# Own places for every tile's results, and a memset between the GpSimd sends

## What was changed

The results, the row numbers (`dest`) and the gates have a place for each of the 71 tiles instead of 8; the results lie in `pT`, the buffer of the attention weights. `take_dest` on DVE no longer waits for an earlier send. The result sends are counted on eight semaphores, one for each batch whose load needs the tile. POOL has a new step `pause`: a memset of a scratch of 128 partitions by 400 float32, which waits for the memset before it; there are six in each iteration of the full list, and seven, seven and eighteen in the three draining ones.

```diff
@@ ORDER["POOL"]: the full iterations
-        ... f_t1 f_send0 f_send1 f_send2 f_send3 f_send4 f_send5 a_rrstd f_send6 f_send7
+        ... f_t1 f_send0 pause f_send1 pause f_send2 pause f_send3 pause f_send4 pause f_send5 a_rrstd
+        f_send6 pause f_send7
@@ TRAIL_ORDER, DRAIN_ORDER: a pause between all sends
@@ LAST_ORDER["POOL"]
-        tile tile tile tile tile tile f_rs f_t0 f_t1 tile tile tile tile f_send0 f_send1 f_send2 tile f_send3 f_send4
-        tile f_send5 f_send6 tile f_send7 tile tile tile tile tile tile tile tile tile tile tile tile
+        tile tile tile tile tile tile f_rs f_t0 f_t1 tile tile tile tile pause f_send0 pause f_send1 pause tile
+        pause f_send2 pause f_send3 pause tile pause f_send4 pause f_send5 pause tile pause f_send6 pause f_send7
+        pause tile pause tile pause tile pause tile pause tile pause tile pause tile tile tile tile tile tile
@@
+PAUSE, PAUSES = 400, 6
+def end_of(n):
+    return next(b for b in range(NB) if n < tiles_before_end_of(b))
@@
-            [[BUFS, ROW], [2, D], [BUFS], [NE], [NE], [2, EARLY_PAD], [2, LATE_PAD]])
+            [[BUFS, ROW], [2, D], [TILES], [NE], [NE], [2, EARLY_PAD], [2, LATE_PAD]])
-        [y_rows] = carve(k_rows[:, :, :, :, :].rearrange("p t h s d -> p (t h s d)").bitcast(F32), [[BUFS, D]])
+        [y_rows] = carve(pT[:, :, :, :].rearrange("p a s w -> p (a s w)"), [[TILES, D]])
-        dest = sb("dest", [P, BUFS], U32)
+        dest = sb("dest", [P, TILES], U32)
+        pause = sb("pause", [P, PAUSE])
@@ load_results (SP)
-                    for i in range(BUFS):
-                        sp.wait_ge(y_out[i], 16 * len(range(i, tiles_before_end_of(b), BUFS)))
+                    for i in range(b + 1):
+                        wait(sp, y_out[i], 16 * len(range(tiles_before_end_of(i - 1), tiles_before_end_of(i))))
@@ body (POOL)
+                    if step == "pause":
+                        held(pool, paused, PAUSES * f.n + pauses[0])
+                        pool.memset(pause[:, :], 0.0).then_inc(paused, 1)
+                        pauses[0] += 1
@@ send_result (POOL)
-                                            bass.IndirectOffsetOnAxis(ap=dest[:, tile.buf:tile.buf + 1], axis=0),
-                                            y_rows[:, tile.buf, :], None).then_inc(y_out[tile.buf], 16)
+                                            bass.IndirectOffsetOnAxis(ap=dest[:, tile.n:tile.n + 1], axis=0),
+                                            y_rows[:, tile.n, :], None).then_inc(y_out[end_of(tile.n)], 16)
@@ take_dest, result (DVE): tile.n in place of tile.buf in gate_col, dest and y_rows, and
-                wait(dve, y_out[tile.buf], 16 * tile.turn)
```

More of the change, by code:

```diff
@@ L85 @@
     "POOL": """
-        p_x1 a_rstd p_rstd p_rs a_ropeq a_ropek p_rope p_cut f_rs f_t0 p_slots f_t1 f_send0 f_send1 f_send2
-        f_send3 f_send4 f_send5 a_rrstd f_send6 f_send7""",
+        p_x1 a_rstd p_rstd p_rs a_ropeq a_ropek p_rope p_cut f_rs f_t0 p_slots f_t1 f_send0 pause f_send1 pause f_send2
+        pause f_send3 pause f_send4 pause f_send5 a_rrstd f_send6 pause f_send7""",
     "SP": """
@@ L174 @@
     "POOL": """
-        p_x1 p_rstd p_rs p_rope p_cut f_rs f_t0 p_slots f_t1 f_send0 f_send1 f_send2 f_send3 f_send4 f_send5
-        f_send6 f_send7""",
+        p_x1 p_rstd p_rs p_rope p_cut f_rs f_t0 p_slots f_t1 f_send0 pause f_send1 pause f_send2 pause f_send3
+        pause f_send4 pause f_send5 pause f_send6 f_send7""",
     "SP": """
@@ L198 @@
     "POOL": """
-        f_rs f_t0 f_t1 f_send0 f_send1 f_send2 f_send3 f_send4 f_send5 f_send6 f_send7""",
+        f_rs f_t0 f_t1 f_send0 pause f_send1 pause f_send2 pause f_send3 pause f_send4 pause f_send5 pause
+        f_send6 f_send7""",
     "SP": """
@@ L217 @@
     "POOL": """
-        tile tile tile tile tile tile f_rs f_t0 f_t1 tile tile tile tile f_send0 f_send1 f_send2 tile f_send3 f_send4
-        tile f_send5 f_send6 tile f_send7 tile tile tile tile tile tile tile tile tile tile tile tile""",
+        tile tile tile tile tile tile f_rs f_t0 f_t1 tile tile tile tile pause f_send0 pause f_send1 pause tile
+        pause f_send2 pause f_send3 pause tile pause f_send4 pause f_send5 pause tile pause f_send6 pause f_send7
+        pause tile pause tile pause tile pause tile pause tile pause tile pause tile tile tile tile tile tile""",
     "SP": """
@@ L229, in steps @@
 def steps(stages, engine):
-    return [s for s in LISTS.get(stages, ORDER)[engine].split() if s[0] in stages or s[:4] in ("warm", "tile", "plan")]
+    return [s for s in LISTS.get(stages, ORDER)[engine].split() if s[0] in stages or s[:4] in ("warm", "tile", "plan", "paus")]
 def is_max(job):
@@ L280, in tiles_before_end_of @@
 def tiles_before_end_of(b):
-    return EARLY + NE if b < SOON - 1 else NE * (b + 1) + NE - 1
+    return 0 if b < 0 else EARLY + NE if b < SOON - 1 else NE * (b + 1) + NE - 1
+def end_of(n):
+    return next(b for b in range(NB) if n < tiles_before_end_of(b))
 def due(n, lag):
@@ L539, in program @@
         sent = sem("sent")
+        paused = sem("paused")
         tables_done = sem("tables_done")
@@ L547, in program @@
         x_in = [sem(f"x_in{i}") for i in range(BUFS)]
-        y_out = [sem(f"y_out{i}") for i in range(BUFS)]
+        y_out = [sem(f"y_out{i}") for i in range(NB)]
         xT_full, xT_free, h_full, e_silu, hid_done, hT_full, hT_free, y_full, y_free, dest_done = (
@@ L1276, in body @@
             def body(stages, a, p, m, f, ring):
+                pauses = [0]
                 for step in steps(stages, "POOL"):
-                    if step == "tile":
+                    if step == "pause":
+                        held(pool, paused, PAUSES * f.n + pauses[0])
+                        pool.memset(pause[:, :], 0.0).then_inc(paused, 1)
+                        pauses[0] += 1
+                    elif step == "tile":
                         tile_step(next(early), body_of_step)
@@ L1721, in take_dest @@
                 dve.wait_ge(x_in[tile.buf], 16 * (tile.turn + 1))
-                wait(dve, y_out[tile.buf], 16 * tile.turn)
-                dve.tensor_copy(gate_col[:, tile.buf:tile.buf + 1], x_rows[:, tile.buf, D + 1:D + 2])
-                dve.tensor_copy(dest[:, tile.buf:tile.buf + 1], x_rows[:, tile.buf, D:D + 1]).then_inc(dest_done, 1)
+                dve.tensor_copy(gate_col[:, tile.n:tile.n + 1], x_rows[:, tile.buf, D + 1:D + 2])
+                dve.tensor_copy(dest[:, tile.n:tile.n + 1], x_rows[:, tile.buf, D:D + 1]).then_inc(dest_done, 1)
             def gated(tile):
@@ L1733, in result @@
                 dve.wait_ge(y_full, tile.n + (E_CREDIT + 1))
-                dve.tensor_scalar(y_rows[:, tile.buf, :], y_bank(tile),
-                                  gate_col[:, tile.buf:tile.buf + 1], None, ALU.mult).then_inc(y_free, 1)
+                dve.tensor_scalar(y_rows[:, tile.n, :], y_bank(tile),
+                                  gate_col[:, tile.n:tile.n + 1], None, ALU.mult).then_inc(y_free, 1)
             stats = ((a_st, a_mv, a_ve, a_rstd, a_nb), (p_st, p_mv, p_ve, p_rstd, p_m2))
```

## What the kernel has to compute

```python
x = x + layernorm(attn(layernorm(x)))                  # one head of 128
x = x + layernorm(ffn(layernorm(x)))
# ffn: h = rmsnorm(x, g1) @ w_down; 16 causal heads of 4; x += o @ w_up; res = x
t = rmsnorm(x, g2).reshape(-1, D)                      # 4096 tokens
vals, idx = top_k(softmax(t @ router_w), 2)
gate = sum(one_hot(idx, 8) * (vals / sum(vals))[..., None], axis=1)
hid = silu(einsum('td,edf->tef', t, w1)) * einsum('td,edf->tef', t, w3)
y = einsum('ted,te->td', einsum('tef,efd->ted', hid, w2), gate)
return res + y
```

## Baseline

| | |
|---|---|
| median of 3 runs | 716.25 us |
| the profiled execution, its own time | 716.49 us |
| its span in the profile | 714.6 us |
| busy: PE, DVE, ACT, POOL | 632.8, 512.2, 395.1, 346.4 us |
| POOL row sends (L1326), result sends (L1335) | 64 of 0.98 us, 71 of 0.99 us |

### One profiled run, no edit

How to read it: one execution, slowest core, us unless ns; L and a number is a source line. 1 busy time by engine, 2 the same in 40 slices (tenths; PEclk the granted TensorE clock), 3 DMA queues, 4 the chain that set the end, 5 groups by cost and what they waited for, 6 DMA issues and landing times.

```text
span 714.6 us, 15252 instructions
## 1 busy us (share of the span) xinstructions
PE 632.8 (89%) x4806; PEld 382.6 (54%) x4806; DVE 512.2 (72%) x1711; ACT 395.1 (55%) x794; POOL 346.4 (48%) x390
## 2 busy tenths in 40 slices
PE   7987699999999999999999999898977979999990
PEld 3434355566546656655665665455544446666660
DVE  7464966877886896888789688668767265447994
ACT  3234266557556656755665665475445465566771
POOL 4042273166359167545915845172112257656783
PEclk9999999999999999999999999999989898999996
DMA  6201001000100100100010010001600114344552
GB/s 172 70 0 31 1 1 30 1 1 11 41 12 1 30 32 1 30 24 8 1 35 27 1 30 31 3 2 45 195 16 27 42 47 114 85 112 135 161 153 92
DMA packets 40217, 33.10 MB, mean 46 GB/s; under 512 B 6672, under 2 KB 37328, under 8 KB 40128
## 3 DMA queue, kind: packets, MB, share of 16 engines
q1 hardware_dynamic: 35824, 23.23, 12.5%
q0 software_dynamic: 4320, 8.92, 3.6%
HBM read 16.92 MB, written 12.01 MB: 40 GB/s over the span
## 4 chain that ended last, share of the span: by engine, by line
PE 48%; DVE 22%; POOL 15%; issue 9%; ACT 3%; SPq 1%; DMA 0%; DVEq 0%; POOLq 0%; ACTq 0%
PE wide L1090 8%; DVE nmax L1397 7%; PE small L864 5%; PE small L909 5%; PE wide L884 4%; PE small L896 3%; PE small L1106 3%; PE small L930 3%; PE small L959 3%; PE small L1097 2%; POOL k_rows L1310 2%; PE small L868 2%; DVE a_xn L1389 2%; DVE a_st L1378 2%; POOL a_work L690 2%
## 5 line engine op out<-in xcount | busy, mean ns | idle before, releaser
L1397 DVE TENSOR_REDUCE nmax<-small 128x1 f32<-128x512 f32 (+3 forms) x352 | 216.2, 637 | 48.2 <-PE small L868 44.8
L1194 ACT ACTIVATE pT<-wide 128x1024 f32<-128x1024 f32 x160 | 159.0, 1022 | 56.8 <-PE wide L889 55.7
L864 PE MATMUL small<-kz,qT 128*128 128x256 bf16 (+3 forms) x512 | 124.2, 303 | 14.9 <-DVE nmax L1397 14.4
L1326 POOL DMA_INDIRECT token_rows<-m_row,place_u x64 | 62.8, 982 | 119.3 <-DVE place_u L1610 90.3
L884 PE MATMUL wide<-qT,kz 128*128 128x512 bf16 (+3 forms) x512 | 96.9, 302 | 9.2 <-DVE qT L1547 8.6
L1335 POOL DMA_INDIRECT result_rows<-k_rows,dest x71 | 70.2, 988 | 46.8 <-issue 25.3
L868 PE MATMUL small<-future_sb,idb 128*128 128x128 bf16 (+2 forms) x352 | 86.1, 245 | 0.0
L909 PE MATMUL small<-pT,v_pad 128*5 128x512 f32 (+3 forms) x1024 | 79.2, 450 | 0.8 <-issue 0.7
L1090 PE MATMUL wide<-kz,a_qkv_sb 128*128 x142 | 74.5, 606 | 0.0
L864 PEld LDWEIGHTS small<-kz,qT 128*128 128x128 bf16 x512 | 43.7, 98 | 50.1 <-DVE nmax L1397 32.6
L884 PEld LDWEIGHTS wide<-qT,kz 128*128 128x128 bf16 x512 | 43.7, 98 | 42.4 <-issue 9.8
(11 more groups left out here) (248 smaller groups left out, 1267.2 us busy)
## 6 DMA issues: line engine op xcount, KB each, us to landing
a_qkv_sb<-token_rows SPq DMA_DIRECT2D x71, 65.0 KB, 1.9
kz<-k_all SPq DMA_DIRECT2D x32, 128.0 KB, 2.4
x<-L_attn_x SPq DMA_DIRECT2D x8, 256.0 KB, 3.6
kz<-L_ffn_w SPq DMA_DIRECT2D x2, 1024.0 KB, 8.0
kz<-result_rows SPq DMA_DIRECT2D x16, 128.0 KB, 2.5
out<-x SPq DMA_DIRECT2D x16, 128.0 KB
result_rows<-k_rows,dest POOLq DMA_INDIRECT x71, 2.4
token_rows<-m_row,place_u POOLq DMA_INDIRECT x64
```

The source lines that it names most:

```text
L864: pe.matmul(bank[:, at:at + keys], qT1[:, m.parity, g, tile * P:(tile + 1) * P], kz[:, m.parity, g, r, 0:keys], start=(r == r0), stop=Fals ...
L1194: act.activation(pT[:, g % 2, s, :], wide[:, w % 2, :], ACT.Exp, scale=SCALE_B)\
L1326: pool.indirect_dma_start(token_rows[:, :], bass.IndirectOffsetOnAxis(ap=place_u[:, n, t:t + 1], axis=0), m_row[:, n, t, :], None).then_in ...
L1397: ins = dve.tensor_reduce(nmax[:, tile, g * R + r0:g * R + r0 + heads], bank[:, 0:heads * (tile + 1) * P].rearrange("p (h k) -> p h k", h= ...
```

## Forecast, written ahead of the run

The prediction took VectorE to set the pace at the batch boundaries of the full iterations and TensorE in the last stage. It added 2.5 us for five boundaries to 716.25, giving about 718.7 us, range 715.6 to 722.0 us.

## Measured

Change in run time: +0.96%.

The changed kernel takes 724.49 us (median of 8 runs, 721.98 to 726.05) against 717.05 us for the kernel before (10 runs, 715.9 to 719.23). The ratio is 1.0096, with a 95% interval of 1.0077 to 1.0116: slower by about 1%, and outside the range forecast. The profiled execution took 721.57 us, and its span is 719.7 us, 5.1 us longer than before.

A forecast was written before the change was run, and what follows sets the result against it.

The forecast's parts named there:

- The boundaries: Full iterations: five pauses ahead of the inverse root delay VectorE about 0.5 us at each of five boundaries, 2.5 us.
- the 0.42 forecast: GpSimd's pauses: one memset of 400 elements was taken to cost 0.42 us, so five cost 2.1 us.
- 716.25 + 2.5: Whole kernel: base time plus the loss at the batch boundaries, with nothing else counted, about 718.7 us.
- The last stage: Ten pauses move the last token send some 4.2 us to about 604.6; TensorE needs it near 615.87, so nothing counted.
- The waits of VectorE that the own places removed: 2.0 us of waits on VectorE disappear beside a TensorE working without a gap, so they return nothing.
- The way to a faster kernel: Boundaries swallow the delay and VectorE's 2.0 us of waits were on the chain: near 714.3 us; faster by over 0.2%: 0.14.

## Review

### Why the prediction was wrong

The main cause of the outcome has two parts, both of the pauses. Between the sends they make GpSimd late at the batch boundaries, where VectorE needs a small inverse root from it and then runs beside its next instructions: 2.6 us in the trace. With the six pauses of a full iteration put where GpSimd idles, the ratio to the kernel before fell from 1.0096 to 1.0049. And their instructions move GpSimd's code, so that in the first draining iteration GpSimd stood still for 2.50 us on the chain, read below as a wait for code; with nothing but 24 tiny memsets added ahead of that place the ratio fell to 1.0028. With both edits it was 1.0006 (0.9989 to 1.0022), although all 60 pauses ran; without any pause it was 0.9997 (0.9977 to 1.0018).

**The boundaries: forecast 2.5 us, and the traces show 2.6, but the agreement is luck.** The forecast said that five pauses ahead of the inverse root use up GpSimd's 1.21 us of slack and that VectorE then starts its normalisation about 0.5 us later at each of five boundaries. Its own terms, 0.9 us of lateness less 0.26 of slack on VectorE, make 0.6 for each and 3.2 in all. The first four boundaries lost 2.56 us together and the fifth about 0.1. A memset took 0.45 us, near the 0.42 forecast, but one pause stretched the distance of two sends by only 0.31 us (from 1.26 to 1.57), since 0.14 us of the issue time between two sends hid behind it. The inverse root then started between 0.2 and 0.9 us late against its batch, and VectorE began its normalisation later by 0.44 us at the first boundary (where GpSimd's slack had been 0.66 us, not 1.21), by 0.09 at the second and the fourth, and no later at the third and the fifth: 0.6 us in all, where 2.5 had been put. The other 2.0 us came in a way that was not counted: with GpSimd late, its instructions ran beside VectorE's, and VectorE's lasted longer. The normalisations cost 1.1 us so at the four boundaries (at the fourth 1.73 us for the four instructions in place of 1.11, beside a send), and the small sum behind them that feeds the next inverse root cost 0.9 us: behind the first boundary it took 0.63 us in place of 0.17, waits for no semaphore of GpSimd's, and ended 0.04 us after a sum of GpSimd's of 128x512 elements that ran beside it. That the overlap makes them longer is read from such coincidences; moving the pauses took away the late start and the overlap together, so no run separates the two.

**The step that failed is the sum itself, "716.25 + 2.5".** It took the pauses by the time in which they run and put their code at nothing without a reason. (Its base was low too, but by less: ten runs of the kernel before have a median of 717.05.) In the first draining iteration GpSimd, which there cuts a matrix into bf16 parts, was on the chain, with about 0.1 us between two operations of the cut, so its new gap of 2.50 us went through: TensorE waited 2.4 us for rows that GpSimd scales behind the cut, and two pairs of traces that differ in the 24 memsets alone lie 2.4 and 3.1 us apart there. That the gap is a wait for code rests on five things: it lies between two operations of GpSimd with nothing in the profile to wait for, the only transfer in it is one packet of an instruction queue, it stayed at the same instruction when the pauses were moved and all work came 2.6 us earlier, it vanished when only the code was shifted, and with it the packets of that queue left the place. The fetch itself isn't seen, and that this queue is GpSimd's is inferred; so the cause by code position is shown, and the fetch as its mechanism is argued. The Trainium skill, in "Runtime: NRT & Kernel Launch", section "Instruction fetch mechanics", says that an engine's sequencer fetches its next block of instructions while it runs the current one, at a cost that is mostly hidden; in this trace the gap read as such a wait was not hidden, at 2.50 us.

**The last stage: nothing forecast, nothing lost.** The last token send was forecast near 604.6 us, from ten pauses ahead of it where the list has eleven; it came at 608.44, in a kernel already 4.7 us late there. TensorE turned the first rows that depend on it at 620.49 in place of 615.87, 4.6 us later, so no later than the rest. Sends of results fell further behind and had caught up by about 638 us, well ahead of the end. The waits of VectorE that the own places removed, 2.0 us, returned nothing, as forecast: without pauses the kernel was as fast as before.

**The way to a faster kernel didn't occur.** The forecast named one, boundaries that swallow the delay and waits of VectorE that had been on the chain; the boundaries lost 2.6 us, and the waits returned nothing.

**What is left.** The two losses make 5.1 us in the traces (the profiled spans differ by 5.1 us too, but with 0.87 us lost to TensorE's clock ahead of the first pause and about as much given back elsewhere), and the medians differ by 7.4. Part of the rest goes with TensorE's clock. Over a whole run its mean granted clock was 0.960 to 0.967 after the change (mean of ten runs 0.964) and 0.962 to 0.971 before (28 runs, 0.967), and the time follows it: before, runs at 0.971 took 715.9 to 716.7 us and those at 0.962 took 718.8 to 719.8. At the same 0.966 the three runs of either kernel average 717.0 and 721.9 us, 4.9 us apart, which is what the two losses come to. Whether the new waits lower the clock or the draw of runs did, no run here settles. By the timed ratios the code wait is worth more (1.0096 to 1.0028, 0.7%) than its 2.5 us in the trace (0.35%), and the two intervals, about 0.2% either way each, leave room for most of that difference; with the pauses moved, the same shift of code was worth 1.0049 to 1.0006, 0.43%, against 3.1 us (0.43%) in the traces. The rest stays open.

### What to carry to other kernels

A filler on an engine that looks half idle is free only where that engine idles: look for the next instruction of that engine that another one waits for, at its slack (here 0.66 to 1.38 us at the five boundaries, ahead of an inverse root of 128x4 elements), and at what will run side by side once it is late. Count an added instruction twice, as time and as code: where an engine with hardly a gap lies on the chain, a wait for its own code goes through (2.4 to 3.1 us here for a gap of 2.50), and it can turn up some way behind the edit. A gap that the profile calls "issue", that stays at its instruction when all work moves in time, and that goes when dummy instructions are put ahead of it is best read as such a wait; here 24 of them in an idle stretch took it off the chain.

### What the hardware showed that was not expected

The gap read as a wait for code was 2.50 us in both runs that had it, to the hundredth, and the packet came about 1.0 us after GpSimd's last operation had ended (0.97 and 0.98). In all six kernels a packet of this queue also comes 1.45 to 1.75 us after GpSimd starts its rotation ahead of that cut, which speaks for the queue being GpSimd's. By the page before, the instruction packets come in two sizes, about 16 KB (43 packets, 0.70 MB) and about 8 KB (30 packets, 0.25 MB); the one in the gap is of the smaller kind.

TensorE's granted clock can differ between two executions that have done the same until then. Windows of 4 us (window: length, busy us of the engines, PEclk), first before, then after the change, more than 100 us ahead of the first pause:

```profile
72.00:76.00 4.00, 2.60 (x19) 1.57 (x17) 3.73 (x14) 0.00 (x0) 0.00 (x0) 1.00 0.00 0
76.00:80.00 4.00, 2.19 (x17) 1.01 (x18) 3.69 (x11) 0.00 (x0) 1.02 (x1) 1.00 0.00 0
80.00:84.00 4.00, 2.84 (x22) 1.40 (x20) 3.86 (x17) 1.45 (x2) 1.44 (x2) 1.00 0.01 4
```

```profile
72.00:76.00 4.00, 2.66 (x19) 1.57 (x17) 3.73 (x14) 0.00 (x0) 0.00 (x0) 1.00 0.00 0
76.00:80.00 4.00, 2.85 (x13) 1.15 (x13) 3.36 (x10) 0.00 (x0) 1.02 (x1) 0.67 0.00 0
80.00:84.00 4.00, 3.46 (x15) 1.76 (x16) 3.90 (x17) 0.40 (x1) 1.26 (x1) 0.50 0.02 4
```

Until then both had the same work with starts equal to within 0.06 us; one then ran at 2.4 GHz throughout and the other fell to 1.2 GHz for some 7 us, which made it 0.87 us late. The profiled executions of the change and of the four kernels derived from it reached the first send between 0.03 us early and 2.97 us late. Such a draw is as large as the effects looked for here, and only following equal instructions through two traces tells it apart from them. The Trainium skill, in "TensorE: Matmul & The Clock Gate", Part 1, says that the point at which the clock changes varies from run to run of one kernel, since the block that watches the activity doesn't start anew with it; the two traces agree, with 0.50 against 1.00 in the same stretch.
